# Values scaled on ScalarE, and a VectorE loop that begins in the middle of a step

### What does this kernel compute?

```python
q, k, v = xn @ Wq, xn @ Wk, xn @ Wv              # xn: layer norm of x, 4 x 1024 x 512
beta = sigmoid(xn @ Wb + bb)                     # one number per token and head
gate = silu(xn @ Wg)
q = layernorm_per_head(silu(causal_dwconv(q, qconv_w, qconv_b)))   # 4 taps
k = layernorm_per_head(silu(causal_dwconv(k, kconv_w, kconv_b)))
def step(S, inp):                                # scan over the tokens
    q_t, k_t, v_t, b_t = inp
    b = b_t[..., None, None]
    S = (1.0 - b) * S + b * (v_t[..., :, None] * k_t[..., None, :])
    return S, einsum('bhvk,bhk->bhv', S, q_t)
s = (o * gate) @ Wo                              # o: the outputs of the scan
g = silu(ffn(xn))                                # on the 512 best tokens of each sequence
return x + s * g
```

### Which lines change?

VectorE's one broadcast product that made `v_beta` is gone; ScalarE makes it with eight activations of 128 columns, each with one scale per partition, between its silu of q and its silu of k. VectorE's step is cut in two halves, and its loop body now begins with the second half of a step (k convolution, state weights, ranks) and ends with the first half of the next. The order of VectorE's operations is otherwise as before.

```diff
@@ ScalarE, step
+                def gate_values():
+
+                    after_step(act, "v_projected", B_.i)
+                    after_step(act, "outputs_mm", 2 * B_.pair - 3)
+                    stand(act, keep["carrier_sp"])
+                    first = B_.par * VC
+                    for c in range(VC):
+                        for h in range(2):
+                            columns = slice((2 * c + h) * P, (2 * c + h + 1) * P)
+                            last = nc.scalar.activation(
+                                v_beta[B_.pair_par][:, first + c, h], ps_proj[:, B_.par, columns], ACT.Identity,
+                                scale=keep["beta_steps"][:, first + c, bass.ds(B_.pair * 2 + h, 1)])
+                    last.then_inc(S["v_beta_done"], 1)
+
                 if B_.live:
                     silu(0)
+                    gate_values()
                     silu(1)
@@ VectorE
-                def gate_values():
-
-                    after_step(dve, "v_projected", B_.i)
-                    after_step(dve, "outputs_mm", 2 * B_.pair - 3)
-                    first = B_.par * VC
-                    gate = keep["beta_steps"][:, first:first + VC, bass.ds(B_.pair * 2, 2)].unsqueeze(3)
-                    nc.vector.tensor_tensor(v_beta[B_.pair_par][:, first:first + VC],
-                                            ps_proj[:, B_.par].rearrange("p (c h t) -> p c h t", h=2, t=P),
-                                            gate.to_broadcast([P, VC, 2, P]), ALU.mult
-                                            ).then_inc(S["v_beta_done"], 1)
-
-                if B_.live:
-                    gate_values()
...
                 if B_.live:
                     shifts()
+
+            def second_half(u, par, odd):
+                A_, C_ = (At(u, par, lag, odd) for lag in (0, LAG_C))
                 if A_.live:
-                    convolve(1)
+                    convolve(1, A_, par)
...
-            steps(dve, step, first_kept_rows)
+            def halves(u, par, odd):
+
+
+                second_half(u, par, odd)
+                carry, odd = (0, odd) if par == 0 else (1, 1 - odd)
+                first_half(u + carry, 1 - par, odd)
+
+            first_half(0, 0, 0)
+            for i in range(2 * PEELED_PAIRS):
+                halves(i // 2, i % 2, i // 2 % 2)
+            for first, last in ((PEELED_PAIRS, PPS - 2), (PPS, PAIRS - 2)):
+                with dve.Fori(first, last, 2) as u:
+                    for i in range(4):
+                        halves(u + i // 2, i % 2, i // 2 % 2)
+                for i in range(2 * last, min(2 * last + 4, N - 1)):
+                    halves(i // 2, i % 2, i // 2 % 2)
+            second_half(PAIRS - 1, 1, (PAIRS - 1) % 2)
+            for i in range(N, N + LAG_D):
+                first_half(i // 2, i % 2, i // 2 % 2)
+                second_half(i // 2, i % 2, i // 2 % 2)
+                first_kept_rows(i)
```

More of the change, by code:

```diff
@@ L994, in chunks, with convolve, first_half @@
                 return ap.rearrange("p (c t) -> p c t", t=P)
-            def step(u, par, odd, split):
-                A_, B_, C_, D_ = (At(u, par, lag, odd) for lag in (0, LAG_B, LAG_C, LAG_D))
[L999 to L1010, removed]
+            def convolve(j, A_, par):
+                n = "qk"[j]
+                projected = ps_proj[:, (par + j) % 2]
+                after_step(dve, n + "_tap", A_.i)
+                for t in range(PAD):
+                    back = PAD - t
+                    if t:
+                        after_step(dve, n + "_conv", A_.i, PAD, t)
+                    nc.vector.scalar_tensor_tensor(out=act_cm[j][:, back:], in0=projected[:, 0:L - back],
+                                                   scalar=conv[par][:, j, t:t + 1], in1=act_cm[j][:, back:],
+                                                   op0=ALU.mult, op1=ALU.add).then_inc(S[n + "_conv"], 1)
+            def first_half(u, par, odd):
+                A_, B_, C_, D_ = (At(u, par, lag, odd) for lag in (0, LAG_B, LAG_C, LAG_D))
                 def statistics(j):
@@ L1078, in step @@
                 if A_.live and not first_done(A_.i):
-                    convolve(0)
+                    convolve(0, A_, par)
                 if B_.live:
```

### What does the profiler show before the change?

The page is one execution under the profiler, slowest core; times in us unless marked ns, Lnnn a source line. Parts: engine busy times, 40 slices in busy tenths (PEclk is TensorE's granted clock), DMA queues, the critical chain, the costliest instruction groups (busy, mean ns, idle before and its releaser), DMA issues. The chain is left out here.

```text
span 2661.6 us, 43731 instructions
## 1 busy us (share of the span) xinstructions
PE 2517.4 (95%) x15296; PEld 2224.4 (84%) x15296; DVE 1813.9 (68%) x3332; ACT 1082.2 (41%) x1513; POOL 847.6 (32%) x442
## 2 busy tenths in 40 slices
PE   4899899999999999999999999997899999999997
PEld 4688788889988988889898898997788887888886
DVE  5679899988888988889888898888431212433232
ACT  5444454444434444444444444444432322422221
POOL 2145445434433434334343434344100000121220
PEclk8899999999999999999999999999999999999999
DMA  7555555654445464444456444453471101441320
GB/s 279 175 171 176 167 191 168 221 190 151 162 142 167 158 222 158 143 153 156 152 192 202 151 155 146 158 183 121 153 237 48 58 37 43 136 154 48 110 83 27
DMA packets 232189, 395.55 MB, mean 149 GB/s; under 512 B 58358, under 2 KB 159990, under 8 KB 219130
## 3 DMA queue, kind: packets, MB, share of 16 engines
q1 hardware_dynamic: 125946, 192.21, 22.0%
q10 hardware_dynamic: 97408, 176.71, 19.7%
q0 software_dynamic: 8704, 25.19, 3.1%
HBM read 304.88 MB, written 97.55 MB: 151 GB/s over the span
## 5 line engine op out<-in xcount | busy, mean ns | idle before, releaser
L1008 DVE SCALAR_TENSOR_TENSOR xn_rows<-ps_proj,conv,xn_rows 128x1021 f32<-128x1021 f32 x381 | 486.9, 1278 | 11.6 <-ACT xn_rows L895 2.5
L1185 PE MATMUL ps_proj<-xt_hi,w_hi 128*128 128x512 f32 x1008 | 418.9, 416 | 38.4 <-DVE rc_v_beta L1061 27.4
L1187 PE MATMUL ps_proj<-xt_hi,w_lo 128*128 128x512 f32 x1008 | 403.0, 400 | 0.0
L1186 PE MATMUL ps_proj<-xt_lo,w_hi 128*128 128x512 f32 x1008 | 402.0, 399 | 0.0
L786 POOL TENSOR_TENSOR rc_k_state<-rc_tok_k,k_norm_rows 128x1024 f32<-128x1024 f32 x64 | 153.5, 2399 | 638.5 <-DVE rc_q_silu L1052 554.7
L1207 PE MATMUL ps_proj<-wv_hi,xt_hi 128*128 128x256 f32 x1024 | 295.3, 288 | 0.6 <-PEq L75 0.6
L1208 PE MATMUL ps_proj<-wv_lo,xt_hi 128*128 128x256 f32 x1024 | 289.8, 283 | 0.0
L1209 PE MATMUL ps_proj<-wv_hi,xt_lo 128*128 128x256 f32 x1024 | 289.6, 283 | 0.0
L1185 PEld LDWEIGHTS ps_proj<-xt_hi,w_hi 128*128 128x128 f32 x1008 | 194.2, 193 | 80.4 <-DVE rc_v_beta L1061 29.8
L1187 PEld LDWEIGHTS ps_proj<-xt_hi,w_lo 128*128 128x128 f32 x1008 | 193.5, 192 | 43.9
L1186 PEld LDWEIGHTS ps_proj<-xt_lo,w_hi 128*128 128x128 f32 x1008 | 194.3, 193 | 36.6
(11 more groups left out here) (181 smaller groups left out, 5762.8 us busy)
## 6 DMA issues: line engine op xcount, KB each, us to landing
rc_q_rows<-scratch_q_rows ACTq DMA_DIRECT2D x64, 1024.0 KB
rc_decay_all<-scratch_decay ACTq DMA_DIRECT2D x64, 512.0 KB, 3.7
rc_cum_all<-scratch_cum ACTq DMA_DIRECT2D x64, 512.0 KB, 4.1
scratch_o<-rc_o_sb ACTq DMA_DIRECT2D x64, 512.0 KB, 4.9
w_hi<-scratch_w_split SPq DMA_DIRECT2D x48, 512.0 KB, 4.0
w_lo<-scratch_w_split SPq DMA_DIRECT2D x48, 512.0 KB, 5.2
wv_hi<-scratch_wv_split SPq DMA_DIRECT2D x24, 512.0 KB, 3.9
wv_lo<-scratch_wv_split SPq DMA_DIRECT2D x24, 512.0 KB, 5.0
```

The lines of the kernel that those rows point to most:

```text
L1008: nc.vector.scalar_tensor_tensor(out=act_cm[j][:, back:], in0=projected[:, 0:L - back], scalar=conv[par][:, j, t:t + 1], in1=act_cm[j][:, ...
L1185: nc.tensor.matmul(out, hi, xt_hi[:, k, cols], start=k == 0, stop=False)
L1186: nc.tensor.matmul(out, hi, xt_lo[:, k, cols], start=False, stop=False)
L1187: last = nc.tensor.matmul(out, lo, xt_hi[:, k, cols], start=False, stop=k == KC - 1)
```

### What were the times without the change?

| what | value |
|---|---|
| time, median of 3 (lowest to highest) | 2673.86 us (2671.39 to 2676.84) |
| the profiled execution's own time | 2663.39 us |
| its span | 2661.6 us |
| TensorE busy (PE) | 2517.4 us, 95% |
| VectorE (DVE), ScalarE (ACT), GpSimd (POOL) busy | 1813.9, 1082.2, 847.6 us |
| TensorE between 300 and 1800 us | busy 1459.03 of 1500 us, granted clock 0.99 |
| v x beta on VectorE (L1061) | 64 times, median 1222 ns |
| ScalarE's first silu, in the step that TensorE begins at 1212.87 | starts at 1215.63 |
| the same in the next step, begun at 1239.10 | starts at 1242.52 |
| VectorE's waits for k's tokens (L1016 for L903), 300 to 1800 us | 70.2 us, 47 times |
| TensorE's waits for VectorE's shifts (L1270 for L1042), 300 to 1800 us | 9.1 us, 5 times |

### Did it help?

The edit saved 1.0% of the run time.

The changed kernel takes 2645.64 us (median; 2642.65 to 2645.71) against 2672.62 us (2669.6 to 2676.84) for the kernel before, measured beside it: a ratio of 0.9895, 95% interval 0.9878 to 0.9912. It is 27 us faster, where 2734 us and a loss were forecast.

The account below looks back on a forecast made before the run. TensorE was taken as the recurrence's limit, only its waits counting: 2674 us + 55 for late scalings + 5 for the loop's edge gave about 2734 us, between 2692 and 2768, slower at 0.82.

Parts of the forecast that it names:

- the scalings: Eight v_beta scalings on ScalarE, 3.19 us together, finish a mean 0.9 us late over some 60 steps, adding about 55 us.
- the edges: VectorE's loop edge, moved before the k convolution: 12 us more, up to 25 us gain if the sequencer runs ahead; 5 more likeliest.
- 2.0 us in one kind of step and 2.7 us in the other: TensorE needs v_beta 6.38 us after its step began; the scalings would finish 1.2 us or, in other-parity steps, 0.5 us late.
- The stall of 6.3 us: VectorE's 6.30 us standstill moves with the loop's edge, 1.2 us under the scores' product; TensorE waits 4.0 us at about 12 edges.
- A slack of 1.1 us: At the edge's new place, the k convolution ends at 1211.80 and TensorE needs it at 1212.87 to begin the next step.
- Only waits were counted: In the recurrence, TensorE is busy for 97% of a 26.2 us step, so only its waits were said to lengthen the kernel.
- The way to the other side: Scalings read PSUM at 0.3 us each or less and the moved stall is hidden: about 2645 us; faster was given 0.13.

### Why was the prediction wrong?

The main cause of the measured outcome: in the kernel before, VectorE stood still for some 6 us each time its loop jumped back (the edge of the loop), because its instructions had to be loaded again (47 pieces of 8 KB between 650 and 1700 us). TensorE waited 2.79 us behind such a stall and ran at half clock behind that. In the changed kernel the instructions are still loaded again, with as many pieces, but its stall is only 2.4 us, of which TensorE waits for about 1.5 us, and it keeps its clock. The scalings on ScalarE, which were to cost 55 us, cost almost nothing. That the stall is a matter of where the code lies was shown by a run of the kernel before with nothing but 70 idle instructions ahead of the loop: no piece in that stretch, a stall of at most 0.6 us, and 2628.84 us in place of 2666.97.

The forecast of 2734 us was 88 us too high. Of these, 52 us are the scalings (55 us forecast, 3.1 us of waits measured between 300 and 1800 us). Another 21 us are the edges (5 us more forecast; TensorE's waits other than those for the scalings fell by 16.0 us). The rest, some 15 us, has no term in the forecast: TensorE's busy time fell by 9.6 us over the whole kernel, and the medians differ by some 6 us more than the two traces do.

- **The product v x beta, made by eight scalings on ScalarE, was to take 3.19 us in a step and to add about 55 us.** Wrong by a size, and the largest part of the miss. The duration was taken from eight scalings of the same shape that read SBUF and also have a bias per partition, 0.40 us each. Those of the change read PSUM without one and take 0.25 us each, 2.0 us together, and TensorE waits 4.1 us for them in the whole kernel. The median of one alone is 379 ns in place of 479. Which of the two differences counts was not tried apart. The Trainium skill, in Perfetto Trace Analysis, section Optimizing Scalar/DVE Operations, gives ScalarE some 93 ns of access per instruction on SBUF and 51 ns on PSUM and says that the profiled latency is about twice that; the sign agrees with these traces, where the spacing differs by about 0.15 us, part of which may be the bias.
- **The scalings had 2.0 us in one kind of step and 2.7 us in the other until TensorE needs their result** (6.38 us after its step's start, less 3.42 or 2.76 us to ScalarE's first silu and 0.97 us for it). Right. At 2.0 us they just fit. With sixteen scalings of 64 columns, 3.16 us in all, TensorE waited 48.7 us for v_beta and the kernel took 2693.81 us, 48 us more than with eight.
- **The stall of 6.3 us was to move with the edge, 1.2 us of it hidden.** Wrong, and the fault in the mechanism: the stall was taken to belong to the edge wherever it stands. Where the code lies well, the edge costs VectorE at most 0.6 us. The stall was 6.0 us in the mean before and 2.4 us after, and it vanished when either half of the change was made alone, which moves the code too: with v x beta alone on ScalarE the kernel took 2630.88 us, with the edge alone moved 2624.38 us. What is hidden by running ahead is about 0.8 us, by the run in which VectorE waited for its own last operation ahead of the jump (2664.28 us).
- **A slack of 1.1 us between the end of the k convolution, ahead of which the edge now stands, and TensorE's need of it.** Right: 1.58 us of wait behind a stall of 2.6 us, a difference of 1.0 us.
- **Only waits were counted.** Incomplete. Behind the wait of 2.79 us at an old edge TensorE ran at half its clock (2.7 us at a granted clock of 0.50). The matmuls of the q and k projections took 1223.9 us in the kernel before, 1207.8 in the changed one and 1208.1 in the kernel before with the idle instructions. In the recurrence TensorE's busy time fell by 12.7 us, about as much as its idle time (13.3 us). The forecast had no such term on either side.
- **The way to the other side** (scalings under 0.3 us each, the stall hidden, 2645 us) named the outcome's time and its first condition rightly. The second was met in part and for another reason: the stall was not hidden but shorter, and TensorE still waited 15.5 us for the k convolution. That the time came out the same is luck: that sum took away the 27.4 us of waits and knew nothing of the clock, while in fact the waits fell by 12.9 us and the faster matmuls gave the rest.

What stays open is why a badly placed loop stalls for 6.3 us in one kernel and 2.6 us in the other, with as many pieces loaded. The traces narrow it. At each of the 21 edges between 300 and 1800 us in the two kernels, VectorE goes on 1.9 to 2.3 us after the load of a piece has begun: at 1299.70 us for a load at 1297.6 in the kernel before, at 1294.84 us for one at 1292.9 in the changed kernel. VectorE had been standing for 4.2 us when that load began in the kernel before, and for 0.7 us in the changed one. So the stall is longer not because a load takes longer, but because the load that ends it begins later. Why it does is not shown: the edge's place in the step and the place of the code differ together in these two kernels. The sequencer's running ahead, 0.8 us, explains a small part at most. The rule that says which places are good is not shown either. VectorE's code had seven layouts in these eight kernels, four good and three bad, and others were not tried.

### What carries over to other kernels?

Idle time "by issue" of several us at a loop's edge is no price of a jump. Look at the packets of the instruction queues inside the loop: if they come in every pass, the body is loaded again, and a shift by some tens of idle instructions ahead of it is the first thing to try and the control for every other edit to that engine's code. Without this control a small edit is credited with what its place in memory did: here the change seemed to be worth 27 us, and nothing of it could be measured once VectorE's code lay well in both kernels. Where the nearest row for a duration reads another memory or has other operands, carry a range; an error of 0.15 us in an instruction that stands eight times in each step ahead of the limiting engine was some 50 us.

### What had not been expected of the hardware

- VectorE's loop of four steps was loaded again in each pass in four kernels (47 to 49 pieces of 8 KB between 650 and 1700 us) and stayed loaded in four others (none). The difference was worth 38 us for the kernel before, and for the changed one 14 us by the ratios (0.9895 and 0.9844, each against the kernel before measured beside it) or 22 us by the times, which were not measured side by side.
- A wait of TensorE of 2.79 us was followed by 2.7 us at a granted clock of 0.50; one of 1.58 us by 2.7 us at 1.00. Waits of 2.1 to 2.4 us, in the run with VectorE drained, were followed by either level. There a stall longer by 0.8 us at ten edges cost 19 us in the median; in the traces, which differ by 23.1 us, TensorE's busy time grew by 13.4 us.
- VectorE, stalled at the edge of its loop, went on 1.9 to 2.3 us after the load of a piece of its instructions had begun, at all 21 edges between 300 and 1800 us in the kernel before and the changed one.
- Halving the columns of a ScalarE scaling from PSUM, from 128 to 64, took its spacing only from 0.25 to 0.20 us.
